# Rows of 64 bytes for the gathered score table and the scattered weight table of a graph attention softmax

## The diff under test

Rows of `t_al` grow from 4 to 16 floats (16 to 64 bytes), those of `t_alpha` from 8 to 16 (32 to 64 bytes). A gather now brings the whole row of 16, of which the last 12 are zeros written in the stage before, so `raw` is no longer cleared, and the sorted position is put into its fifth column after the gathers. `gat_sums` uses the same width for its tile and its load.

```diff
-ROWA = 8
+ROWA = 16
+ROWL = 16
@@ scores_and_sort
-        al = [sb(f"al{u}", [P, 4, HEADS]) for u in range(BUFS)]
+        al = [sb(f"al{u}", [P, 4, ROWL]) for u in range(BUFS)]
+        al_zeroed = sem("al_zeroed")
@@ VectorE, at its start
+            for u in range(BUFS):
+                dve.memset(al[u][:], 0.0).then_inc(al_zeroed, 1)
@@ ScalarE
-                act.copy(al[u][:], sps[:, :, 0:HEADS]).then_inc(al_ready[u], 1)
+                act.copy(al[u][:, :, 0:HEADS], sps[:, :, 0:HEADS]).then_inc(al_ready[u], 1)
+            act.wait_ge(al_zeroed, BUFS)
@@ gat_softmax, GpSimd
-                    pool.indirect_dma_start(raw[:, c, 0:HEADS], None, T["al"],
+                    pool.indirect_dma_start(raw[:, c, :], None, T["al"],
                                             bass.IndirectOffsetOnAxis(from_idx[:, c:c + 1], 0)).then_inc(gathered[u], 16)
@@ VectorE, at its start
-            link(dve.memset(raw[:, :, HEADS + 1:ROWA], 0.0))
-            link(dve.tensor_copy(raw[:, :, HEADS], rec[:, 2, :]))
@@ VectorE, behind the waits for the gathers
+            link(dve.tensor_copy(raw[:, :, HEADS], rec[:, 2, :]))
@@ tables
-    T["al"] = dram("t_al", (EP, HEADS))
+    T["al"] = dram("t_al", (EP, ROWL))
     T["alpha"] = dram("t_alpha", (SORTN, ROWA))
```

## What the kernel has to compute

```python
h = (x @ W).reshape(N, H, C)                     # H = 4 heads, C = 32
row, col = (edge_index[0], edge_index[1])        # src, dst
s_src = jnp.einsum('nhc,hc->nh', h, a_src)
s_dst = jnp.einsum('nhc,hc->nh', h, a_dst)
alpha = jax.nn.leaky_relu(s_src[row] + s_dst[col], negative_slope=0.2)
m = jnp.maximum(jax.ops.segment_max(alpha, row, num_segments=N), 0.0)
ex = jnp.exp(alpha - m[row])
seg_sum = jax.ops.segment_sum(ex, row, num_segments=N)
deg = jax.ops.segment_sum(jnp.ones((E,), x.dtype), row, num_segments=N)
denom = seg_sum + (jnp.float32(E) - deg)[:, None] * jnp.exp(-m)
alpha_n = ex / denom[row]
msg = alpha_n[:, :, None] * h[col]
out = jax.ops.segment_sum(msg, col, num_segments=N).reshape(N, H * C) + bias
```

## Where the time went without the edit

| what | value |
|---|---|
| time, median of 3 runs | 7875.75 us (7867.92 to 7881.49) |
| the profiled execution's own time | 7882.69 us |
| its span | 7880.8 us |
| busy: TensorE, VectorE, ScalarE, GpSimd | 4003.6, 3565.4, 2689.2, 3760.5 us |
| gathers of `t_al`, 392, start of the first and of the last | 1389.0 and 1913.9 us |
| scatters to `t_alpha`, 392, start of the first and of the last | 2384.2 and 2909.8 us |
| items of the node work (adds of line 1070) that start in 1389 to 1915, 1915 to 2384, 2384 to 2911 us | 10, 88, 12 |
| start of the first and of the last of those 88 adds | 1937.6 and 2294.6 us |
| clearing of `gsu_raw` ahead of its load | 2.67 us |

### Profiler output for the unedited kernel

One profiled execution on the slowest core, in us unless ns is written; L12 is line 12 of the kernel. 1 busy time (PEld: TensorE's weight loads), 2 busy tenths in 40 slices (PEclk: granted clock), 3 DMA queues, 4 the chain that ended last, 5 costly groups with the idle time before them and its releaser, 6 DMA issues. The chain is left out here.

```text
span 7880.8 us, 85274 instructions
## 1 busy us (share of the span) xinstructions
PE 4003.6 (51%) x18822; PEld 3170.6 (40%) x18822; DVE 3565.4 (45%) x12700; ACT 2689.2 (34%) x6766; POOL 3760.5 (48%) x4124
## 2 busy tenths in 40 slices
PE   2444444112961118825467764444556886555554
PEld 1443344101641015514356643333544554554554
DVE  4474444001671005548711135553334665656565
ACT  0114455001861018815433324442222332222222
POOL 3655655775006750003255532225665664666665
PEclk9655555555985559957689975556766656767766
DMA  1235666111851016624445547775777996333333
GB/s 51 64 87 183 187 191 188 32 22 49 261 175 34 21 39 214 217 64 132 110 132 151 149 136 193 191 192 155 177 180 180 219 220 151 98 100 99 101 98 78
DMA packets 1395766, 1048.50 MB, mean 133 GB/s; under 512 B 171017, under 2 KB 1232586, under 8 KB 1395521
## 3 DMA queue, kind: packets, MB, share of 16 engines
q1 hardware_dynamic: 1279294, 866.89, 39.6%
q0 software_dynamic: 112896, 179.36, 9.9%
q10 hardware_dynamic: 3458, 1.02, 0.1%
HBM read 603.60 MB, written 448.78 MB: 134 GB/s over the span
## 5 line engine op out<-in xcount | busy, mean ns | idle before, releaser
L985 POOL DMA_INDIRECT t_alpha<-gsm_raw,gsm_edge_idx x392 | 402.1, 1026 | 593.8 <-DVE gsm_raw L1107 469.4
L1128 PE MATMUL gsm_zr<-kept_ident,gsm_zT 128*128 128x128 f32 x784 | 141.0, 307 | 938.8 <-ACT gsm_zT L1030 629.4
L1952 POOL DMA_INDIRECT out_dram<-mss_o,kept_scat_idx x392 | 390.8, 997 | 362.9 <-ACT mss_o L1297 272.3
L511 POOL DMA_INDIRECT sort_xd<-in_x_dram,kept_dst_idx x392 | 380.2, 970 | 383.5 <-DMA t_xdst<-sort_xd 238.5
L1417 POOL DMA_INDIRECT asc_xs<-t_t,kept_idx_a x392 | 370.8, 946 | 360.6 <-issue 120.4
L1336 POOL TENSOR_TENSOR l_xb<-l_x,kept_bias 128x512 f32<-128x512 f32 x98 | 135.0, 1379 | 843.2 <-DMA l_x<-t_xdst 842.5
L741 PE MATMUL sort_sps<-kept_wa,sort_xdT 128*128 128x4 f32 x784 | 220.8, 352 | 607.4 <-ACT sort_xsT L765 565.3
L1128 PEld LDWEIGHTS gsm_zr<-kept_ident,gsm_zT 128*128 128x128 f32 x784 | 89.8, 150 | 988.9 <-ACT gsm_zT L1030 676.6
L1822 POOL DMA_INDIRECT gs_xs<-t_z,kept_idx_a x392 | 370.7, 946 | 240.6 <-PE gs_tp L194 93.6
L978 POOL DMA_INDIRECT gsm_raw<-t_al,gsm_from_idx x392 | 402.2, 1026 | 155.7 <-issue 123.7
L1724 POOL DMA_INDIRECT gs_xs<-t_t,kept_idx_b x392 | 370.7, 946 | 214.0 <-issue 107.0
(11 more groups left out here) (527 smaller groups left out, 12851.6 us busy)
## 6 DMA issues: line engine op xcount, KB each, us to landing
t_t<-sort_o SPq DMA_DIRECT2D x66, 792.0 KB
t_x<-gsm_o SPq DMA_DIRECT2D x196, 264.0 KB
sort_x<-in_x_dram SPq DMA_DIRECT2D x66, 768.0 KB
gsm_x<-t_t SPq DMA_DIRECT2D x196, 256.0 KB
t_z<-gsm_z SPq DMA_DIRECT2D x196, 256.0 KB
out_dram<-gsm_o SPq DMA_DIRECT2D x196, 256.0 KB
gs_cont<-t_cont SPq DMA_DIRECT2D x196, 256.0 KB
t_t<-l_o SPq DMA_DIRECT2D x98, 264.0 KB
```

The lines of the kernel that those rows point to most:

```text
L511: pool.indirect_dma_start(xd[u][:, j, :], None, A["x"], bass.IndirectOffsetOnAxis(K["dst_idx"][:, c:c + 1], 0)).then_inc(gathered[u], 16)
L985: pool.indirect_dma_start(T["alpha"], bass.IndirectOffsetOnAxis(edge_idx[:, c:c + 1], 0), raw[:, c, :], None).then_inc(scattered[u], 16)
L1952: pool.indirect_dma_start(T["out"], bass.IndirectOffsetOnAxis(K["scat_idx"][:, c:c + 1], 0), o[u][:, j, :], None, bounds_check=N - 1, oob_ ...
```

## Measured

The kernel now needs 0.56% more time.

| | before | after |
|---|---|---|
| median of 10 runs each | 7882.03 us (7860.40 to 7890.34) | 7924.64 us (7911.16 to 7932.49) |
| ratio | 1 | 1.0056, 95% interval 1.0046 to 1.0067 |
| span of the profiled execution | 7880.8 us | 7926.6 us |

The changed kernel is slower by 42.6 us of the medians, and by 45.8 us of the spans (both spans are of one profiled execution).

What follows compares the result with a forecast made beforehand. GpSimd's unbroken row of indirect instructions was taken to starve TensorE still, leaving the weight table's load as the main added cost: 7875.75 + 57 + 2.6 + 0.5 - 1.5, about 7934 us, range 7890 to 7955.

Steps and rivals of the forecast that it cites:

- the one load of the whole weight table: Sums stage: 62 us from issue to use, some 26 GB/s, alone on the path; twice the bytes add about 57 us.
- TensorE would stay starved: Softmax stage: beside gathers and scatters, rows of 64 bytes issue as before, about 1.34 us each, and TensorE gains nothing.
- GpSimd's unbroken row of indirect DMA instructions: Softmax stage, both indirect stretches: GpSimd issuing back to back, 402 us busy in about 526, starves TensorE, not small rows.
- one stretch of the attention stage: Whole node rows gathered; matmuls ended near 4564.7 us, ScalarE got the product at 4570.24, just after the run's last gather.
- The way to the other side: Softmax stage: if short rows hold TensorE back, 830 us less, ending near 7105 us; faster by over 0.2% had chance 0.17.
- The clearing of the longer tile: Sums stage, before the weight table's load: clearing its tile, 2.67 us, doubles, adding 2.6 us.
- The copy moved behind the gathers: Softmax stage: putting the sorted position into its column after the gathers adds 0.5 us.
- The clearing that went away: Softmax stage: the columns of `raw` no longer cleared save 1.5 us.
- the wider stores of the score table run under the sort stage: Sort stage: storing the wider score rows is hidden there; no term in the sum.

## Review

### Why the prediction was right, and where a term of it missed

The change gave the gathered scores and the scattered weights rows of 64 bytes. It cost 42.6 us of 7882 (ratio 1.0056, 1.0046 to 1.0067). 7934 us was predicted, 7925 measured. Part of that closeness is luck: the forecast added 58.6 us to 7875.75, the median of three runs, and the median of ten is 7882.03. The cost itself was put 16 us too high.

**The main cause is the one load of the whole weight table in the stage that sums the weights.** The tile is 127 partitions of 392 rows, in one DMA; its bytes doubled with the row, and it went from 61.9 to 120.9 us from issue to use, +59.0 us, at 26 GB/s, with no engine at work beside it. The prediction had +57, twice the bytes at the same rate. With the weight rows put back to 32 bytes, and the score rows kept at 64, the load was back at 61.9 us and the kernel at 0.9988 (0.9976 to 1.0000) of the one before. With the same load cut into DMAs of 112 and 15 partitions it took 16.7 us for 64-byte rows and 10.0 for 32-byte ones, and the changed kernel came out at 7769.01 us beside 7771.99 for the kernel before with the same cut, on a chip where the kernel before without it takes 7820.18. So it is the shape of that DMA that made the wider row dear. The Trainium skill, page "DMA: Bandwidth & Descriptors", section "Why a DMA increments its semaphore by 16 and not by 1", says that the number of engines of such a DMA is the largest number up to 16 that divides the outermost dimension of both its sides, and gives 127 partitions as a case of one engine. By that rule the two pieces run on 16 and 15 engines. The traces agree: while the uncut load runs, the busy share of the 16 DMA engines is 0.06, one in 16, and with the cut it is 0.99; 3.19 MB in 120.9 us are 26 GB/s, and in 16.7 us 191 GB/s.

**That TensorE would stay starved was right.** Beside the 392 gathers and the 392 scatters of the softmax stage TensorE did 10 and 12 of 196 node items (512 nodes of a dense layer each), against 88 in the open stretch between. The prediction held that GpSimd's unbroken row of indirect DMA instructions does that, not short rows, from one stretch of the attention stage where the gathered rows are long and TensorE's result still came out 5.6 us late, just as GpSimd's run of gathers ended. That piece of evidence was weaker than it looked: in the same stretch after the change the product came out 5 us late too, but before the last gather of the run had begun. After the change the counts were 10, 88 and 12 again. With gathers of 512 bytes a row from the input in place of the score rows (the scores left out) they were 10, 88 and 12 too, and the time 7821.76 us against 7820.18. And with rows of 16 and 32 bytes, but GpSimd waiting for an item of TensorE ahead of every four indirect DMAs, TensorE recorded 1851 matmuls in 615 us beside the gathers instead of 230 in 526, and one run of the kernel took 7283.8 us instead of 7879.1. The way to the other side that the prediction named, 830 us off the stage if rows of 64 bytes freed TensorE, could thus be had to 595 us, but by pauses and not by longer rows.

TensorE's clock is not the cause either. The granted clock was 0.54 beside the gathers and 0.89 in the open stretch, a factor under 2, and an item took 56 us instead of 4.1 (88 adds in 357 us). In the sort stage of the kernel before, the clock is lower still, at 0.50 (1.2 of 2.4 GHz), and GpSimd issues gathers too (187 in 300 us, one each 1.6 us, with waits between them), and TensorE records 552 matmuls in 300 us (columns: busy us and count of TensorE's matmuls, its weight loads, VectorE, ScalarE, GpSimd, then granted clock, DMA share, GB/s):

```profile
1000.00:1300.00 300.00, 123.77 (x552) 114.58 (x552) 131.39 (x507) 142.73 (x394) 176.58 (x187) 0.50 0.60 184
```

**The small terms.** The clearing of the longer tile was put at +2.6 us and is 5.29 against 2.67. The copy moved behind the gathers was put at +0.5 and takes 0.52. The clearing that went away was put at -1.5; it took 1.04 us, ended 2.37 us before VectorE's next instruction, which waited for a DMA, and so was worth nothing.

**The step that missed** is "the wider stores of the score table run under the sort stage", taken as no effect. In the traces the stage ends sooner: the first gather behind it starts at 1375.5 us instead of 1389.0, -13.5. On another chip the two kernels with wide score rows start it at 1361.0 and 1359.5 us, two with rows of 16 bytes at 1373.0 and 1374.5. So with the score table's rows of 64 bytes the gathers start 12 to 15 us sooner there, by one trace of each kernel; in the times it does not show apart from the noise: 5.6 us with the old load and 3.0 us with the cut one. 59.0 + 2.6 - 13.5 = 48.1 us, as the first load of the next stage shows (+48.3); the span ends 45.8 later. The stores of that table are the part of the sort stage that the change touches beside four small clearings. How they set the pace was not shown: GpSimd's idle time before its gathers there, put down to the stores of the gathered rows, is 238.5 us before and 216.2 after, but 175.4 and 182.7 in another pair that differs in the same way.

### What to carry to other kernels

Before a row is widened, look at who else moves the table: here a scatter took GpSimd 0.97 us with rows of 32 and of 64 bytes alike, but the bulk load of the table was alone on the path and took twice as long. A DMA with 127 partitions outermost deserves a cut into 112 and 15 first: here that took 52 us off the load of the kernel before. When an engine does a tenth of its usual work through a whole stretch, see what another engine does in that stretch, and break that pattern before the data that it moves is reshaped. Where GpSimd issues indirect DMAs back to back beside other work, try pacing it on a semaphore of that work: here it was worth 595 us, in one run.

### What the runs showed of the hardware

While GpSimd issued indirect DMAs without a pause, one each 1.34 us, TensorE went through an item of 20 matmuls and 20 weight loads in 56.3 us, which is the time of 42 GpSimd instructions. That is about one TensorE instruction to each, by the counts; that they go one for one is not shown, and beside the scatters, as closely issued, an item took 47.0 us (12 adds in 517 us). It can't be read from TensorE's own rows, where a matmul lasts a third of a microsecond. It shows in its consumers. The timeline of the changed kernel, without GpSimd's rows:

```profile
1654.05 0.69 DVE L1073 SCALAR_TENSOR_TENSOR gsm_y<-gsm_hp,gsm_x 128x512 f32<-128x512 f32 x1 [35.49 <-remote]
...
1661.26 1.11 PE L1132 MATMUL gsm_zr<-kept_ident,gsm_zT 128*128 128x128 f32 x4 [42.15 <-ACT gsm_zT L1035]
...
1663.88 1.64 PE L1137 MATMUL gsm_hp<-kept_w,gsm_zT 128*128 128x128 f32 x8
...
1683.00 0.58 ACT L1040 COPY gsm_z<-gsm_zr 128x512 f32<-128x512 f32 x1 [8.75 <-issue]
1710.33 0.69 DVE L1073 SCALAR_TENSOR_TENSOR gsm_y<-gsm_hp,gsm_x 128x512 f32<-128x512 f32 x1 [35.57 <-remote]
```

ScalarE copies the product of line 1132, begun at 1661.26, at 1683.00, and VectorE takes that of line 1137, which ends near 1665.5 by its row, at 1710.33; both consumers had idled until then, ScalarE 8.75 us and VectorE 35.57. The results come out in the middle of GpSimd's row, not at its end. The Trainium skill, page "Perfetto Trace Analysis", section "Tensor Engine Instruction (MATMUL, LD_WEIGHTS)", says that the profiler estimates the end of such an instruction from its size and does not observe it; this trace agrees, the product of line 1137 being taken some 45 us behind its printed end. What in the row of GpSimd's instructions holds TensorE, and how short a pause is enough, no run here tells: with the pauses, no wait of GpSimd before a gather, from 1400 us on, was longer than 3.5 us, those put down to TensorE were 30 and 66.8 us together, and the items took 6.5 us.
